# A message-passing layer on one core: rows scattered to three tables, a shorter first row group, and the last 500 nodes as two halves

## The chip, the core and the metric

The kernel runs on one core of one Trainium2 chip. The metric is the device time of one launch in microseconds (us). The engines are PE (TensorE), DVE (VectorE), ACT (ScalarE), POOL (GpSimd) and SP (SyncE, which here only issues DMAs). Each works through its own list of instructions in order; semaphores order them against each other and against the DMAs.

## The reference

One layer of a graph network over 12,500 nodes of 128 features and 400,000 edges whose destinations are sorted. What it computes, cut to the core:

```python
rbf = jnp.exp(-(distances[:, None] - centers) ** 2 / (2.0 * width * width))      # 50 centres, cutoff 10
cut = 0.5 * (jnp.cos(jnp.pi * distances / CUTOFF) + 1.0) * (distances <= CUTOFF)
W = (jax.nn.silu(rbf @ fw1 + fb1) @ fw2 + fb2) * cut[:, None]
messages = (h[src] @ pw + pb) * W
agg = jax.ops.segment_sum(messages, dst, num_segments=num_atoms)
y = h + (jax.nn.silu(agg @ mw1 + mb1) @ mw2 + mb2)
x = _layernorm(x + y)
```

An edge longer than 10 adds nothing. Of the 400,000 edges about 71,100 are near enough; both kernels keep those alone.

## The kernel before

**Compaction.** The edges lie as 640 rows of 625 columns, five row groups of 128 rows (one row per partition). For one row group DVE marks the far edges and counts them along the row (`drop_far`, L970 to L985), and then moves the near edges to the row's front in ten steps (`shift_by`, L990 to L998): step k moves by 2^k columns, with one bitwise-and for the mask and three predicated copies (of the remaining moves L996, the distances and the ids L998). `pair_up` (L1003, L1004) writes distance and id side by side into 640 slots, and the whole 640 KB go to the DRAM table `pair_rows` (SP L385; for group 0 POOL L584).

**Tiles.** The near edges, read as one list, are 564 tiles of 128 edges: 141 macros of 4 tiles, 36 units of 4 macros, and five tile groups beginning at tiles 0, 96, 208, 320 and 436. For tile group k each of 128 partitions has to find its 128 edges. PE sums the counts to the end of every row (`spread_ends` L769, taken by `take_ends` L1016), the ends go to DRAM (SP L390), DVE finds the row in which its tile begins (`find_rows` L1021 to L1025), POOL fetches the ends of four rows around it (`gather_quad` L561), DVE makes three addresses (`address_pieces` L1030 to L1038) and checks them (L1043 to L1055), POOL gathers three pieces (`gather_pieces` L569), and DVE puts them together (`select_pieces` L1061 to L1068). The distances go to DRAM (SP L395; group 0 POOL L588). Then come the tables by tile: source nodes (`tables_src`, turned by PE and taken L1080), the cosine cutoff (L1084 to L1106), destinations and windows (to L1137). For k > 0 all this is spread over the macros of the group ahead: step n is done at macro `GROUP_STARTS[k - 1] / 4 - 3 + n`, with the `N_...` numbers saying which step is which.

**Start.** x is projected in 25 slices of 512 nodes: PE turns (L753) and projects (L761), ACT copies (bias L639, L634, L652), SP stores to `proj_rows` (L433) and loads the next x (L400). After the last slice ACT clears `agg` in five pieces (L664) and makes the first radial functions.

**Main loop.** `load_unit` (SP L402 to L407) broadcasts a unit's distances from DRAM to `dist_bc`, two DMAs to 64 partitions each; it waits for the squares of an earlier unit (L481). Once in four macros ACT makes `radial` (square L671, exp L674, each with a table load); for every macro PE multiplies (`first_layer` L789), ACT applies silu (L679), PE multiplies again (L795, L798), POOL gathers four tiles of projected source rows (L575), DVE multiplies the two (`message` L1177), PE sums by destination (L807) with a membership matrix of DVE (L1171), and DVE adds to `agg` (L1193).

**Nodes.** The nodes are 25 chunks of 512 (the last of 212). `NODE_AFTER` says after which macro a chunk is complete. Then PE multiplies (L820), ACT applies silu (L686), PE multiplies (L826, L829), DVE adds to x (`residual` L1201), takes means and variances (L1207, L1210), roots in batches (L1215 to L1223), ACT normalises (L695; the last chunk DVE L1232) and SP stores (L459). Where a chunk has 53 rows, its transfers are split into 48 and 5 rows (`parts_of`). The last three chunks are handled after the loop, in an order written out by hand.

Of the kernel before, what the change touches and what calls it, by code (L numbers as in the profile page):

```python
# [16 lines left out]
EDGE_COLS = 625  # L17
ROWS = EDGES // EDGE_COLS
ROW_GROUPS = ROWS // P
ROW_SLOTS = -(-EDGE_COLS // P) * P  # L20
STEPS = EDGE_COLS.bit_length()
# [5 lines left out]
NO_ROW = 1.0e6  # L27
# [14 lines left out]
UNITS = -(-TILES // UNIT)  # L42
SLOT_MACROS = 4
# [3 lines left out]
def group_of(m):  # L47
# [13 lines left out]
CHUNK_NODES = P * CHUNK  # L61
CHUNKS = -(-NODES // CHUNK_NODES)
# [3 lines left out]
NODE_AFTER = (30, 42, 51, 58, 65, 71, 76, 81, 86, 91, 95, 99, 103, 107, 111, 114, 118, 121, 125, 128, 131, 134,  # L66
              137, 139, 141)


ENDING = CHUNKS - 3  # L70


ROOTS = ((0, 4), (4, 8), (8, 12), (12, 16), (16, 20), (20, 22), (22, 24), (24, 25))
# [16 lines left out]

N_DROP, N_SHIFT0, N_PAIR = 0, 3, 3 + STEPS
N_SPREAD, N_ENDS, N_FIND, N_ADDRESS = 3, 5, 6, 9
N_SELECT, N_ANGLE, N_COSINE, N_ROWS, N_TABLES = 18, 19, 20, 21, 23
# [7 lines left out]
def chunk_nodes(i):  # L101

    n = min(CHUNK_NODES, NODES - i % CHUNKS * CHUNK_NODES)
    return n, n // CHUNK


def is_last(i):

    return i % CHUNKS == CHUNKS - 1


def parts_of(i):


    n = chunk_nodes(i)[1]
    return [(0, n)] if n % 16 == 0 else [(0, n // 16 * 16), (n // 16 * 16, n)]


def transfers(i):

    return sum(len(parts_of(j)) for j in range(i % RING, i + 1, RING))
# [11 lines left out]
def build(nc, x, src, dst, edge_weight, fw1, fb1, fw2, fb2, pw, pb, mw1, mb1, mw2, mb2, out):  # L133
    ctx = ExitStack()
    with ctx:
# [7 lines left out]
        pair_rows = nc.dram_tensor("pair_rows", (ROWS * ROW_SLOTS, 2), I32).ap()  # L143
        row_ends = nc.dram_tensor("row_ends", (ROWS + 8, 1), F32).ap()
        tile_dist = nc.dram_tensor("tile_dist", (UNITS * UNIT, P), F32).ap()

        pairs_of_row = pair_rows.rearrange("(r s) c -> r (s c)", s=ROW_SLOTS)
        ends_flat = row_ends.rearrange("r a -> a r")
        edge_tiles = [a.rearrange("(t s) -> t s", s=P) for a in (edge_weight, src, dst)]
        edge_rows = [a.rearrange("(r c) -> r c", c=EDGE_COLS) for a in (edge_weight, src, dst)]  # L150

        def rows_of(table, i):
            first, n = i % CHUNKS * CHUNK_NODES, chunk_nodes(i)[0]
            return table[first:first + n, :].rearrange("(p j) f -> p (j f)", j=CHUNK)
# [114 lines left out]
        def node_bank(i):  # L269

            return ps_rows if i % CHUNKS == CHUNKS - 2 else ps_node
# [103 lines left out]
        def _(sp):  # L375
# [38 lines left out]
            for i in range(2, RING):  # L414
                load_x(i, x_loaded)
# [976 lines left out]
```

## Time and profile before

| | us |
|---|---|
| median of 3 runs | 1001.81 |
| lowest and highest | 998.71 and 1011.26 |
| the profiled execution | 1007.06 |
| its span, first to last instruction | 1005.2 |

In the profiled execution PE is busy 64%, DVE and POOL 57% and ACT 35% of the span; the mean granted TensorE clock is 0.79 of full speed. All three runs and the profiled one are of the same kernel. What is said of stages below comes from the one profiled execution; 5.3 us lie between its time and the median.

### The profile page before, as it was taken

The numbers are of one execution on the slowest core, as the hardware profiler recorded it, in microseconds if no ns is written. First come the engines' busy times: TensorE is split into PE (matmuls) and PEld (weight loads), VectorE is DVE, ScalarE is ACT, GpSimd is POOL, SyncE is SP. The second block draws the span as 40 slices with busy tenths as digits, with TensorE's granted clock in tenths as the row PEclk, the third lists the DMA queues.
The fourth block names the chain that finished last, engine by engine and source line by source line (L and its number), as shares of the span: only waits on it lengthen the run. The fifth ranks groups of instructions, "written<-read, shape, count | busy, mean of one in ns | idle before, by whom it ended". The sixth has DMA issues, their size and how long they took to land.

```text
span 1005.2 us, 12094 instructions
## 1 busy us (share of the span) xinstructions
PE 644.0 (64%) x3572; PEld 548.8 (55%) x3572; DVE 576.6 (57%) x2138; ACT 356.4 (35%) x486; POOL 575.3 (57%) x639
## 2 busy tenths in 40 slices
PE   6845665666657578385737577585747558577574
PEld 5734554556546457274626566474646447456463
DVE  6766852657944556486537359762845344454447
ACT  5983122222223223232431533052333423343253
POOL 4056656667666566656565565566656465656640
PEclk9967777787877687777968778667878788778798
DMA  7951524321315322131424313133422342251112
GB/s 272 321 144 50 162 60 118 84 66 43 82 45 138 84 71 58 45 74 45 133 79 133 85 43 80 37 107 103 105 59 56 93 119 61 57 157 48 45 55 73
DMA packets 56911, 92.65 MB, mean 92 GB/s; under 512 B 12996, under 2 KB 32260, under 8 KB 56840
## 3 DMA queue, kind: packets, MB, share of 16 engines
q1 hardware_dynamic: 37576, 52.14, 17.8%
q0 software_dynamic: 19168, 39.68, 16.0%
q8 instruction: 30, 0.49, 0.2%
q14 instruction: 41, 0.34, 0.1%
q10 hardware_dynamic: 96, 0.00, 0.0%
HBM read 75.40 MB, written 16.37 MB: 91 GB/s over the span
## 4 chain that ended last, share of the span: by engine, by line
DVE 27%; PE 26%; another core or an unknown queue 24%; issue 12%; ACT 7%; DMA 2%; DVEq 1%; POOL 0%; SPq 0%; POOLq 0%
PE ps_w L798 7%; PE ps_sum L807 7%; PE ps_h L789 6%; DVE agg L1193 4%; DVE message L1177 4%; DVE near_dist L998 2%; DVE near_ids L998 2%; PE ps_w L795 2%; DVE move L996 2%; DVE member L1171 2%; PE ps_node L829 2%; ACT act_t L679 1%; PE ps_node L820 1%; ACT L679 1%
## 5 line engine op out<-in xcount | busy, mean ns | idle before, releaser
L575 POOL DMA_INDIRECT gathered<-proj_rows,src_tab x564 | 546.0, 968 | 329.6 <-DVE message L1177 169.0
L807 PE MATMUL ps_sum<-member,message 128*128 128x64 f32 x1128 | 184.1, 317 | 98.9 <-DVE message L1177 67.6
L1177 DVE TENSOR_TENSOR message<-ps_w,gathered 128x512 f32<-128x512 f32 x141 | 97.5, 691 | 260.5 <-remote 138.9
L807 PEld LDWEIGHTS ps_sum<-member,message 128*128 128x128 f32 x1128 | 175.6, 236 | 107.9 <-DVE message L1177 74.3
L679 ACT ACTIVATE act_t<-ps_h 128x512 f32<-128x512 f32 x141 | 81.7, 595 | 403.5 <-remote 200.9
L798 PEld LDWEIGHTS ps_w<-fw_sb,act_t 128*128 128x128 f32 x1128 | 186.8, 235 | 20.0 <-issue 5.1
L795 PE MATMUL ps_w<-bias_rhs,one_lanes 128*128 128x512 bf16 x141 | 65.2, 463 | 205.7 <-ACT act_t L679 149.4
L789 PE MATMUL ps_h<-rbf,fw_halves 128*128 128x256 f32 x564 | 181.4, 448 | 15.2 <-issue 15.1
L1193 DVE TENSOR_TENSOR agg<-agg,ps_sum 128x64 f32 x564 | 121.9, 216 | 118.3 <-remote 81.8
L798 PE MATMUL ps_w<-fw_sb,act_t 128*128 128x128 f32 x1128 | 184.7, 318 | 0.0
L1171 DVE TENSOR_SCALAR member<-iota_f,dst_tab,cut_tab 128x64 f32<-128x64 f32 x564 | 177.8, 325 | 0.9 <-issue 0.7
L795 PEld LDWEIGHTS ps_w<-bias_rhs,one_lanes 128*128 128x128 bf16 x141 | 14.9, 106 | 234.1 <-ACT act_t L679 165.6
L789 PEld LDWEIGHTS ps_h<-rbf,fw_halves 128*128 128x128 f32 x564 | 116.8, 226 | 44.0 <-issue 32.8
L686 ACT ACTIVATE node_act<-ps_node,mb_col 128x512 f32<-128x512 f32 (+1 forms) x24 | 16.2, 677 | 219.4 <-remote 114.8
L679 ACT ACT_TABLE_LOAD x36 | 46.2, 1283 | 0.7
L674 ACT ACT_TABLE_LOAD x35 | 44.9, 1283 | 0.6
L671 ACT ACTIVATE square<-dist_bc,rbf_shift,rbf_scale 128x1024 f32<-128x1024 f32 x36 | 44.4, 1232 | 0.0
L695 ACT ACTIVATE x_ring<-x_ring,shift,rstd 128x128 f32<-128x128 f32 x96 | 39.1, 483 | 4.6 <-DVEq L1225 4.6
L674 ACT ACTIVATE rbf<-square 128x1024 f32<-128x1024 f32 x36 | 38.0, 1057 | 0.4
L998 DVE COPY_PREDICATED near_dist<-moves_now,near_dist 128x624 f32<-128x624 int16 (+9 forms) x50 | 37.3, 747 | 0.2
L998 DVE COPY_PREDICATED near_ids<-moves_now,near_ids 128x624 int32<-128x624 int16 (+9 forms) x50 | 37.1, 743 | 0.0
L996 DVE COPY_PREDICATED move<-moves_now,move 128x624 int16<-128x624 int16 (+8 forms) x45 | 34.4, 764 | 1.5
(154 smaller groups left out, 490.2 us busy)
## 6 DMA issues: line engine op xcount, KB each, us to landing
dist_bc<-tile_dist SPq DMA_DIRECT2D x70, 256.0 KB
x_ring<-in_x SPq DMA_DIRECT2D x48, 256.0 KB, 4.7
gathered<-proj_rows,src_tab POOLq DMA_INDIRECT x564
proj_rows<-x_ring SPq DMA_DIRECT2D x24, 256.0 KB, 4.4
out_nodes<-x_ring SPq DMA_DIRECT2D x24, 256.0 KB
pair_rows<-pairs SPq DMA_DIRECT2D x4, 640.0 KB
near_dist<-in_edge_weight SPq DMA_DIRECT2D x5, 312.5 KB
src_in<-in_src SPq DMA_DIRECT2D x5, 312.5 KB
```

Of the source, the lines that this page charges most:

```text
L575: nc.gpsimd.indirect_dma_start(out=gathered[:, slot, :], out_offset=None, in_=proj, in_offset=bass.IndirectOffsetOnAxis(ap=table[:, c:c + ...
L674: nc.scalar.activation(rbf[:, parity, :, :], square[:, :], ACT.Exp, scale=-1.0 / (2.0 * WIDTH * WIDTH)).then_inc(p.rbf_ready, 1)
L679: nc.scalar.activation(act_t[:, parity, :], ps_h[parity][:, :], ACT.Silu).then_inc(p.act_ready, 1)
L789: last = nc.tensor.matmul(ps_h[n % 2][:, 256 * half:256 * half + 256], fw1_halves[:, half, :], rbf[:, parity, n % MACRO, :], start=True, s ...
L795: nc.tensor.matmul(ps_w[n % 2][:, :], one_lanes[:, 0:P], bias_rhs[:, FB2, :, :], start=True, stop=False, skip_group_check=True)
L798: last = nc.tensor.matmul(ps_w[n % 2][:, t * P:(t + 1) * P], act_t[:, n % 2, t * P:(t + 1) * P], fw2_sb[:, :], start=False, stop=True, ski ...
L807: last = nc.tensor.matmul(ps_sum[m % 2][:, WINDOW * t:WINDOW * (t + 1)], message[:, m % 2, t * P:(t + 1) * P], member[:, m % 2, t, :], sta ...
L996: step(V.copy_predicated(move[:, 0:keep], moves_now[:, s:EDGE_COLS], move[:, s:EDGE_COLS]))
L998: step(V.copy_predicated(kept[:, 0:keep], moves_now[:, s:EDGE_COLS], kept[:, s:EDGE_COLS]))
L1171: V.tensor_scalar(member[:, m % 2, t, :], iota_f[:, 0:WINDOW], dst_tab[k % 2][:, c:c + 1], cut_tab[k % 2][:, c:c + 1], ALU.is_equal, ALU.mult)
L1177: V.tensor_tensor(message[:, n % 2, :], ps_w[n % 2][:, :], gathered[:, MACRO * slot:MACRO * (slot + 1), :].rearrange("p t f -> p (t f)"), ...
L1193: V.tensor_tensor(agg[:, bass.ds(start, WINDOW)], agg[:, bass.ds(start, WINDOW)], ps_sum[m % 2][:, WINDOW * t:WINDOW * (t + 1)], ALU.add). ...
```

## The change

1. **Rows.** The five row groups have 509, 660, 660, 660 and 636 columns. Group 0 needs nine shifts, the others ten. Of a compacted row 144 slots (group 0) or 192 are kept; shifts of 256 and 512 move only those columns of distance and id. Slots beyond a row's count become 20.0 (far) and id 0.
2. **Three tables.** One indirect DMA of POOL scatters a row group's 128 compacted rows to their places in the list of near edges; row r goes to table r mod 3, so that neighbours don't overwrite each other. The tables are filled beforehand with 20.0 and 0: 128 tiles of each by POOL at the start, 438 of each by SP (`empty_rest`) behind `load_unit(2)`. A tile group's three pieces are then three plain loads (POOL for group 0, else SP `load_pieces` at step 15, which waits for the scatter), and DVE takes the or of three ids and the minimum of three distances. The row ends in DRAM, the quad gather, the search, the 15 piece gathers and the five stores of 640 KB go; PE sums starts with three one-column matmuls.
3. **Start.** On SP x(0), x(1) and the bias of the projection come first, then row group 0; row group 1 is loaded behind the whole projection; eight weight loads move to POOL; the first store of distances moves from POOL to SP behind the projection's last store; ACT clears `dist_bc`.
4. **Broadcasts.** `dist_bc` is loaded for 51 partitions of each half rather than 64.
5. **Nodes.** 24 chunks of 500 nodes (125 rows of 4) and two halves of 250 (125 rows of 2). Transfers of 125 rows go in one piece, the outputs of the last ones in 112 and 13 rows. Tile groups begin at 0, 88, 200, 316 and 436.
6. **End.** The last radial, of a unit with one macro, covers 256 columns and is made at macro 136 rather than 138. The residuals and statistics of chunks 22 and 23 are done before the last message (before: after it). The roots of both come behind that message, the halves 24 and 25 follow the last sum, and DVE normalises both; ACT alternates node silu and normalise.

The core of the diff:

```diff
-EDGE_COLS = 625
+ROW_COLS = (509, 660, 660, 660, 636)
+STEPS = [cols.bit_length() for cols in ROW_COLS]
+KEPT = (144, 192, 192, 192, 192)
-GROUP_STARTS = (0, 96, 208, 320, 436, TILES)
+GROUP_STARTS = (0, 88, 200, 316, 436, TILES)
...
-                    sp.dma_start(dist_bc[64 * half:64 * half + 64, parity, 0:macros, :],
-                                 v.rearrange("m t s -> m (t s)").partition_broadcast(64)).then_inc(loaded[parity], 16)
+                    sp.dma_start(dist_bc[64 * half:64 * half + RBF + 1, parity, 0:macros, :],
+                                 v.rearrange("m t s -> m (t s)").partition_broadcast(RBF + 1))\
+                      .then_inc(loaded[parity], 16)
...
+            def scatter_rows(g):
+                pool.wait_ge(addressed, g + 1)
+                pool.wait_ge(compacted, g + 1)
                 nc.gpsimd.indirect_dma_start(
-                    out=quad[:, :], out_offset=None, in_=row_ends,
-                    in_offset=bass.IndirectOffsetOnAxis(ap=row_at_i[:, 0:1], axis=0)).then_inc(quad_loaded, 16)
+                    out=slot_tables, out_offset=bass.IndirectOffsetOnAxis(ap=address_i[:, 0:1], axis=0),
+                    in_=pairs[:, 0:KEPT[g], :].rearrange("p s c -> p (s c)"), in_offset=None).then_inc(rows_stored, 16)
...
+            def load_pieces(k):
+                sp.wait_ge(rows_stored, 16 * (k + 1))
+                for c in range(THIRDS):
+                    sp.dma_start(pieces[c][:, :, :].rearrange("p s c -> p (s c)"),
+                                 table_part(c, GROUP_STARTS[k], P)).then_inc(pieces_loaded, 16)
...
             def shift_by(g, k):
-                s = 1 << k
-                keep = EDGE_COLS - s
+                s, cols = 1 << k, ROW_COLS[g]
+                if k >= STEPS[g]:
+                    return
+                keep = min(cols - s, KEPT[g]) if s >= 256 else cols - s
...
-                if m % MACRO == 2 and unit < UNITS:
-                    radial(main, unit, unit % 2, 32 * (unit // 2 + 1))
+                if unit < UNITS and m % MACRO == (2 if unit + 1 < UNITS else 0):
+                    radial(main, unit, unit % 2, 32 * (unit // 2 + 1), min(MACRO, MACROS - MACRO * unit))
...
+            residual(ENDING + 1)
+            statistics(ENDING + 1)
             messages(main, m, m, m % SLOT_MACROS, 64 * (m // SLOT_MACROS + 1))
-            residual(ENDING)
+            roots(ENDING, 2)
             for t in range(MACRO):
                 add_tile(m, t, starts[t])
-            statistics(ENDING)
-            residual(CHUNKS - 2)
-            statistics(CHUNKS - 2)
-            roots(ENDING, 2)
-            residual(CHUNKS - 1)
-            statistics(CHUNKS - 1)
-            roots(CHUNKS - 1, 1)
-            normalise(CHUNKS - 1)
+            residual(WHOLE_CHUNKS)
+            statistics(WHOLE_CHUNKS)
+            residual(WHOLE_CHUNKS + 1)
+            statistics(WHOLE_CHUNKS + 1)
+            roots(WHOLE_CHUNKS, 2)
+            normalise(WHOLE_CHUNKS)
+            normalise(WHOLE_CHUNKS + 1)
```

## Rows read from the trace of the kernel before

**Rows 1.** The page's busy time and its chain that ended last.
```profile
PE 644.0 (64%) x3572; PEld 548.8 (55%) x3572; DVE 576.6 (57%) x2138; ACT 356.4 (35%) x486; POOL 575.3 (57%) x639
DVE 27%; PE 26%; another core or an unknown queue 24%; issue 12%; ACT 7%; DMA 2%; DVEq 1%; POOL 0%; SPq 0%; POOLq 0%
```

**Rows 2.** Waits of all engines: waiting instruction, releaser, total us, times, longest.
```profile
ACT act_t L679 <- remote: 200.9, 27, 19.1
POOL gathered L575 <- DVE message L1177: 169.0, 54, 7.2
```

**Rows 3.** Timeline of macro 0 and around macro 134: start, duration, instruction, [idle before].
```profile
64.47 0.98 POOL L575 DMA_INDIRECT gathered<-proj_rows,src_tab  x1 [0.30 <-issue]
...
76.19 1.05 PE L798 MATMUL ps_w<-fw_sb,act_t 128*128 128x128 f32 x8
...
80.64 0.69 DVE L1177 TENSOR_TENSOR message<-ps_w,gathered 128x512 f32<-128x512 f32 x1 [8.14 <-remote]
...
936.96 0.89 PE L789 MATMUL ps_h<-rbf,fw_halves 128*128 128x256 f32 x3 [1.05 <-issue]
...
942.01 0.60 ACT L679 ACTIVATE act_t<-ps_h 128x512 f32<-128x512 f32 x1 [13.47 <-remote]
```

**Rows 4.** Timeline of two macros in which DVE also shifts a row group.
```profile
254.59 0.69 DVE L1177 TENSOR_TENSOR message<-ps_w,gathered 128x512 f32<-128x512 f32 x1
...
260.89 0.69 DVE L1177 TENSOR_TENSOR message<-ps_w,gathered 128x512 f32<-128x512 f32 x1
```

**Rows 5.** Groups of instructions of DVE and POOL: count | busy us, mean ns.
```profile
L998 DVE COPY_PREDICATED near_dist<-moves_now,near_dist 128x624 f32<-128x624 int16 (+9 forms) x50 | 37.3, 747 | 0.2
L1066 DVE COPY_PREDICATED piece<-from_next,piece 128x256 int32<-128x256 int32 x10 | 4.5, 448 | 0.3
L1022 DVE TENSOR_REDUCE row_at<-ended 128x1 f32<-128x128 f32 (+4 forms) x5 | 2.8, 553 | 0.2
L1003 DVE TENSOR_SCALAR pairs<-near_ids 128x640 int32<-128x640 int32 x5 | 2.4, 486 | 0.0
L1068 DVE SCALAR_TENSOR_TENSOR row_dist<-piece,row_a 128x128 f32<-128x128 f32 x5 | 1.5, 295 | 0.2
...
L569 POOL DMA_INDIRECT piece<-pair_rows,address_i x15 | 14.3, 952 | 19.0 <-issue 11.3 <-DMA pair_rows<-pairs 7.7
```

**Rows 6.** Timeline of the start, from the first pieces to the first radial.
```profile
54.66 0.48 DVE L1061 TENSOR_SCALAR from_next<-iota_f,splits 128x128 int32<-128x128 f32 x2 [10.26 <-DMA piece<-pair_rows,address_i]
...
55.99 4.57 ACT L664 ACTIVATE agg<-ones_cols 128x2560 f32<-128x2560 f32 x2 [1.41 <-issue]
...
59.05 1.34 SPq L406 DMA_DIRECT2D dist_bc<-tile_dist  x2
...
67.14 1.23 ACT L671 ACTIVATE square<-dist_bc,rbf_shift,rbf_scale 128x1024 f32<-128x1024 f32 x1
```

**Rows 7.** DMA queues: packets, MB, share of 16 engines; stage 25 to 50 us (last: clock, DMA share, GB/s).
```profile
q1 hardware_dynamic: 37576, 52.14, 17.8%
q8 instruction: 30, 0.49, 0.2%
...
25.00:50.00 25.00, 21.86 (x170) 19.19 (x170) 17.92 (x49) 23.09 (x44) 1.64 (x3) 1.00 0.95 325
```

**Rows 8.** One line's instructions: the broadcasts and their readers.
```profile
L406 SPq DMA_DIRECT2D dist_bc<-tile_dist x72: 477/606/917, 59.0 to 915.0; - x72
L671 ACT ACTIVATE square<-dist_bc,rbf_shift,rbf_scale x36: 1225/1230/1250, 67.1 to 972.1; 128x1024 f32<-128x1024 f32 x36
```

**Rows 9.** Timeline of the end: the last message, the last normalise and an earlier residual.
```profile
979.58 0.68 DVE L1201 SCALAR_TENSOR_TENSOR x_ring<-x_ring,ps_node 128x512 f32<-128x512 f32 x1
980.29 0.87 DVE L1207 BATCH_NORM_STATS2 stats<-x_ring 128x6 f32<-128x128 f32 x4
...
988.60 0.68 DVE L1177 TENSOR_TENSOR message<-ps_w,gathered 128x512 f32<-128x512 f32 x1
...
1000.89 1.11 DVE L1232 TENSOR_SCALAR x_ring<-x_ring,rstd,shift 53x128 f32<-53x128 f32 x4
```

More of the change, by code:

```diff
@@ L13 @@
 P = 128
-EDGE_COLS = 625
[L18 to L21, printed above, removed]
+ROW_COLS = (509, 660, 660, 660, 636)
+ROW_FIRST = [P * sum(ROW_COLS[:g]) for g in range(len(ROW_COLS))]
+MAX_COLS = max(ROW_COLS)
+ROW_GROUPS = len(ROW_COLS)
+STEPS = [cols.bit_length() for cols in ROW_COLS]
+KEPT = (144, 192, 192, 192, 192)
+MAX_KEPT = max(KEPT)
+THIRDS = 3
 ID_BITS = NODES.bit_length()
@@ L222, in build @@
+        pieces_f = [piece.bitcast(F32) for piece in pieces]
+        row_ids = sb("row_ids", [P, P], I32)
         row_dist = sb("row_dist", [P, P])
@@ L439, in _ @@
+            load_edges(1)
+            for i in range(SLICES - RING, SLICES):
+                sp.wait_ge(proj_stored[i % RING], 16 * slice_transfers(i))
             sp.sem_inc(proj_table, 1)
+            store_dist(0)
             def prepare(m):
@@ L691, in normalise @@
                 act.wait_ge(node_scaled, BATCH_OF[i] + 1 if i < CHUNKS else len(ROOTS) + i - CHUNKS + 1)
-                rows = chunk_nodes(i)[1]
-                for t in range(CHUNK):
-                    row = x_ring[0:rows, i % RING, t * P:(t + 1) * P]
-                    last = nc.scalar.activation(row, row, ACT.Identity, scale=rstd[0:rows, i % RING, t:t + 1],
-                                                bias=shift[0:rows, i % RING, t:t + 1])
+                for t in range(per_row(i)):
+                    row = chunk_rows(i)[:, t * P:(t + 1) * P]
+                    last = nc.scalar.activation(row, row, ACT.Identity, scale=rstd[0:CHUNK_ROWS, i % RING, t:t + 1],
+                                                bias=shift[0:CHUNK_ROWS, i % RING, t:t + 1])
                 last.then_inc(node_normed, 1)
@@ L716, in _ @@
                 nodes(m)
-            node_silu(CHUNKS - 2)
-            node_silu(CHUNKS - 1)
-            for i in range(ENDING, CHUNKS - 1):
-                normalise(i)
+            node_silu(ENDING + 1)
+            normalise(ENDING - 1)
+            node_silu(WHOLE_CHUNKS)
+            normalise(ENDING)
+            node_silu(WHOLE_CHUNKS + 1)
+            normalise(ENDING + 1)
             act.wait_ge(outside_ready, 1)
@@ L844, in _ @@
             pe.wait_ge(pw_loaded, 16)
[L845 removed]
+            for i in range(SLICES):
                 project(i)
[L847 removed]
+                if i + 2 < SLICES:
                     turn(i + 2)
@@ L997, in shift_by @@
-                for kept in (near_dist[:, g % 2, :], near_ids[:, :]):
-                    step(V.copy_predicated(kept[:, 0:keep], moves_now[:, s:EDGE_COLS], kept[:, s:EDGE_COLS]))
+                done(V.tensor_scalar(moves_now[:, 0:cols], move[:, 0:cols], s, None, ALU.bitwise_and))
+                if k + 1 < STEPS[g]:
+                    V.copy_predicated(move[:, 0:cols - s], moves_now[:, s:cols], move[:, s:cols])
+                V.copy_predicated(near_dist[:, g % 2, 0:keep], moves_now[:, s:s + keep], near_dist[:, g % 2, s:s + keep])
@@ L1000, in pair_up, with mark_kept @@
+                step(V.copy_predicated(near_ids[:, 0:keep], moves_now[:, s:s + keep], near_ids[:, s:s + keep]))
+            def mark_kept(g):
+                n = KEPT[g]
+                step(V.tensor_scalar(behind[:, 0:n], iota_f[:, 0:n], counts[:, g:g + 1], FAR, ALU.is_ge, ALU.mult))
+                step(V.tensor_scalar(within[:, 0:n], iota_f[:, 0:n], counts[:, g:g + 1], -1.0, ALU.is_lt, ALU.mult))
             def pair_up(g):
-                wait_stored(dve, first_rows_stored, rows_stored, g)
+                n = KEPT[g]
+                if g > 0:
+                    dve.wait_ge(rows_stored, 16 * g)
```

601 lines of the change are left out of this document (293 added, 308 removed).

## The prediction

> **What bounds the kernel now.** I read the page's shares first. No engine is full: PE is busy 64% of the span, DVE and POOL 57% each, and the chain that ended last is made of DVE 27%, PE 26% and 24% "another core or an unknown queue"; POOL has 0% of it [rows 1]. So time taken off POOL alone is worth nothing, and time taken off DVE is worth something only where DVE is the last to be ready.
>
> Next came the waits. POOL stands 169.0 us waiting until a message frees a gather buffer: it is ahead of DVE, not behind it. ACT stands 200.9 us in 27 waits before a silu, for which the trace names no instruction as releaser [rows 2]. The timeline shows what these are. The fourth gather of macro 0 was issued at 64.47 and PE's last product for it ended at 77.24, yet the message starts at 80.64; around macro 134 the product for a silu ended at 937.85 and the silu starts at 942.01 after 13.47 us of idleness [rows 3]. I call these the holds: the inputs seem to be there, and the release comes late. 24% of 1005.2 is 241 us, and nothing in the change aims at it.
>
> The third thing to see is a macro in which DVE prepares the next row group. The messages of 254.59 and 260.89 stand 6.30 us apart, and the second begins with no idle time in front of it [rows 4]. Here DVE is what sets the pace, and a microsecond of preparation less is a microsecond less.
>
> **Rows and tables, group by group.** The group rows give the costs of DVE [rows 5].
>
> - Shifts: a copy takes 0.747 us on average, 30 per group at most, so 22.4 us. The columns rise from 625 to 660 (5.6%), at most +1.25; for distance and id the step of 256 copies 192 columns instead of 369, and half of two such copies is about 0.4. Net +0.8.
> - Search for the row: the sum of 0.553 and two shorter instructions go: −1.1 (at most 3 × 0.553).
> - Putting pieces together: two masked copies of 0.448 and four instructions on 128 columns (0.295 by the row for one) make 2.1; four of 0.295 replace them: −0.9.
> - Pairing: two of 0.486 on 640 slots become two on 192 (about 0.3), and two of that size that mark the kept slots are new: +0.2.
> - Spreading the counts and copying the ends: two on 128 columns, at most 0.3 each, become a one-column copy: −0.5. Addresses: about four small instructions fewer, each below 0.295: −0.8 (0 to −1.2). The flags stay about as many: 0.
>
> Sum: −2.3 us of DVE per group. Four groups are prepared inside the loop, so −9.2. Where a hold lies in the same macro the saving vanishes into it, so I take about 60%: **−6**, with bounds 0 (all swallowed) and −10.
>
> POOL loses 12 piece gathers of 0.952 and their issue in the loop, and four fetches of row ends; it gains four scatters, which no row shows. I bound one by 0.952 (as an indirect load) and by ten times that. POOL's cover is its lead: the gathers of macro 0 were out 16 us before its message [rows 3], and 169.0 us of waiting lie behind it [rows 2]. Between the bounds it costs 0; if the cover were gone, it would be at most 9 us per group. The new chain is scatter, `load_pieces`, choice. DVE has the pairs at step 13 and chooses at step 17; POOL's scatter stands ahead of its gathers of step 18, which wait for the message of step 14 only (four buffers). So three macros of some 6 us [rows 4] lie between, 18 us for a scatter and a load, where DVE's whole wait for the first pieces, the store of 640 KB in it, was 10.26 [rows 6]. What is queued on SP behind that wait are the broadcasts, whose lead is large (below), and the outputs, which nobody waits for soon. I take 0; with the cover gone a few us per group, kept for the range.
>
> **The start.** Before, DVE waited 10.26 us for the first pieces, and the first gather could not go before 60.57 or so; but the first radial started at 67.14 straight behind the clearing of `agg`, which began at 55.99 [rows 6]. So the earlier tables of group 0 buy nothing: what sets the start is ACT, through the projection. Between 25 and 50 us the DMA engines are 95% busy at 325 GB/s, and ACT 23.09 of 25 us [rows 7]. The 640-KB store that disappears there is 2.0 us of that traffic, and row group 1 (three loads of 312.5 KB), moved behind it, 2.9; ACT can gain no more than its idle 1.9 us, and a little from the bias loaded earlier. So the ACT chain starts the first radial some 2 us earlier.
>
> Against this stand the broadcasts of 51 partitions. Before, the queue's 37576 packets took 17.8% of 16 engines' span, so 76 ns each [rows 7]; a unit's 512 packets of 1 KB (64 partitions, four runs, two halves) over 16 engines take 32 × 76 ns = 2.4 us, and, issued at 59.05, they are there well before 67.14 [rows 6]. Now there are 408 packets. No row shows how a row count that isn't a multiple of 16 is spread: over 16 engines it is 2 us, over one 31 us. With 5 us of room the first case costs 0 and the second some 25. I take 0, as the row of 64 partitions is nearest: start **−2**, bounds −2 and +24.
> The Trainium skill ("DMA: Bandwidth & Descriptors", "Why a DMA increments its semaphore by 16 and not by 1") says that a transfer uses the largest number of engines up to 16 that divides its slowest dimension. By that rule 51 partitions go over 3 engines, and 136 packets of 76 ns make 10.3 us (an estimate); the sum for the start would be about +4 rather than −2. No run here shows it yet.
>
> In the loop the broadcasts are hidden either way. The last one is issued at 915.0 and the last square starts at 972.1, 57 us later [rows 8].
>
> **The end.** The last message starts at 988.60 and the span ends at 1005.2, so 16.6 us lie behind it; the last normalise of DVE alone starts at 1000.89 and takes 1.11 [rows 9]. In the new order two whole chunks' residuals and statistics (0.68 and 0.87, with 0.38 or so for the averages: 2 us each [rows 9]) leave this tail, and one more small residual and four short normalise instructions join it. Following the new order from the message on: roots 1.8, sums to 3.7, then the last half's product, silu, product and residual to about 6.1, statistics to 6.7, roots to 8.5, both halves normalised by 9.6, and the output some 3.2 as now (1005.2 less 1002.0): about 13 instead of 16.6. But 2 to 4 us of the work now stand in front of the last message, where DVE is busy. The last radial on a quarter of the columns saves three quarters of 1.23 on ACT [rows 6], twice with its exp, off the path or on it. Net **−1**, bounds −4 and +2.
>
> Chunks of 500 nodes cost one more residual and node product in all, off the loop's path: 0.
>
> **The sum.** −6 − 2 − 1 = −9 on the profiled execution's 1007.06, that is 998. I take 2 off the gain for the one cost that is sure to lie somewhere in the start (SP has more issues between the projection's last store and the first broadcast): −7. The profiled execution stands 5.3 above the median of the runs shown; on the median's scale the forecast is 1001.81 − 7 = **995**.
>
> **Rivals.**
>
> - *Holds shrink with the traffic.* If the late releases are code or semaphore traffic queued behind data packets (the instruction queue has 30 packets, about as many as ACT has holds, 27 [rows 2, 7]; this is only a likeness of counts), less data shortens them. 72 broadcasts less 52 KB each (3.7 MB) and 3.2 MB of row stores are gone, some 2 MB of table filling and scatters come: 9% of the 52.14 MB of that queue [rows 7]. 9% of 241 us is −22, with the rest **about 975**. For it: the holds' size. Against it: they occur in quiet stages too, and the last lines of the loop show them with POOL idle.
> - *POOL was the pace after all.* Sixteen indirect loads and their waits less, some 30 to 40 us: **962**. Against it: 0% of the chain and 169.0 us of waiting on messages [rows 1, 2].
> - *Nothing moves.* DVE's saving disappears in holds and the start and end cancel: **1001**. For it: holds in most macros.
> - *The broadcasts use few engines.* Three, say: 408 packets of 76 ns [rows 7] are 10.3 us a unit, the first radial waits about 4 us, the second unit lands 10 us later still, while the first four macros need no second unit: start +4 to +6 rather than −2, so **1002**. For it: the row count is odd. Against it: no row shows it. (The Trainium skill's rule above gives just this number of engines.)
> - *Slower.* The broadcasts go over one engine or two. Place: the wait of the first two squares. Price: 16 to 31 us per unit, two units in a row before the loop runs on its lead, so +20 to +45, **about 1030**. It decides as soon as a unit takes longer than the 5 us of room plus the four macros that the first unit covers (some 25 us). Against it: 57 us of lead afterwards, so it is paid once.
>
> **Chances.** Forecast (985 to 1000) 0.40, holds shrink 0.18, POOL 0.04, nothing moves 0.15, three engines 0.15, slower 0.08. A difference of 2% (20 us: below 982 or above 1022) is about what a measurement of this kernel can tell from no change. Below 982 lie the holds' case and POOL's, and a little of the forecast's lower end: 0.24. Above lies the one- or two-engine case and a little of phases that fall badly: 0.09. Between them 0.67. For the range I leave out POOL's case, the upper half of the slower one and the lowest part of the holds' case: 972 to 1014. The forecast's own range is 985 to 1000.
>
> **What would show it.** Start: the first square at 65, not 67.14, and no wait on `dist_bc`; a wait there speaks for few engines, and its length says how few. Loop: macros with shifts about 0.3 us shorter where DVE has no idle time, POOL's wait on messages longer than 169.0 (by what it no longer does), no wait of DVE at the choice of pieces. End: 13 us from last message to end. ACT's unnamed waits near 200.9; if they fall by a tenth or more while the shift macros keep their length, the holds' case is it. The forecast is wrong if DVE waits for pieces, if SP's wait for a scatter holds up a broadcast, or if the holds move by more than the rest together.

## The result and the profile after

The kernel after takes 963.02 us (median of ten runs, 954.52 to 966.01), the kernel before beside it 1004.3 (ten runs, 998.71 to 1012.91). The ratio is 0.9568, 95% interval 0.953 to 0.9607: faster by 41.3 us, where −7 was forecast. The profiled execution took 961.65, its span is 959.9. Medians here and below are over all runs of a kernel; ratios and intervals leave out runs more than 1.5% slower than its fastest.

The page after, busy time and the chain that ended last (to compare with [rows 1]):

```profile
PE 638.6 (67%) x3595; PEld 543.8 (57%) x3595; DVE 558.7 (58%) x2086; ACT 357.6 (37%) x488; POOL 574.2 (60%) x637
...
another core or an unknown queue 26%; PE 22%; DVE 18%; ACT 15%; issue 14%; DMA 3%; DVEq 1%; SPq 0%
```

The waits after, as in [rows 2]:

```profile
ACT act_t L715 <- remote: 221.3, 35, 15.1
DVE message L1226 <- remote: 155.1, 40, 8.3
POOL gathered L608 <- DVE message L1226: 148.7, 53, 6.8
```

DVE lost 17.9 us of work, POOL 1.1 on balance. POOL still has 0% of the chain, and the unnamed waits have grown, though 41 us are gone. Nothing here says where they went. The groups of POOL by line do (busy us, mean ns | idle before and what ended it); its gathers are the 564 indirect loads of projected source rows. Before:

```profile
L575 POOL DMA_INDIRECT gathered<-proj_rows,src_tab x564 | 546.0, 968 | 329.6 <-DVE message L1177 169.0 <-issue 157.5 <-DVEq L1081 3.0
...
L561 POOL DMA_INDIRECT quad<-row_ends,row_at_i x5 | 4.9, 971 | 18.8 <-DVEq L1026 16.0 <-DMA row_ends<-ends 2.8
```

After:

```profile
L608 POOL DMA_INDIRECT gathered<-proj_rows,src_tab x564 | 553.9, 982 | 329.3 <-issue 165.8 <-DVE message L1226 148.7 <-SPq L471 14.8
L603 POOL DMA_INDIRECT slot_tables<-pairs,address_i x5 | 5.1, 1017 | 15.3 <-DVEq L1075 14.1 <-issue 1.2
```

With the pieces of [rows 5], POOL spent 4.9 + 18.8 + 14.3 + 19.0 = 57.0 us off its gathers before, and 5.1 + 15.3 = 20.4 after. The difference, 36.6, is near the gain; the experiments ask how much of the gain it is.

The start (timeline):

```profile
59.35 13.29 SPq L446 DMA_DIRECT2D dist_bc<-tile_dist  x6
...
68.76 1.24 ACT L707 ACTIVATE square<-dist_bc,rbf_shift,rbf_scale 128x1024 f32<-128x1024 f32 x1 [2.72 <-DMA dist_bc<-tile_dist]
...
76.79 0.69 DVE L1226 TENSOR_TENSOR message<-ps_w,gathered 128x512 f32<-128x512 f32 x1 [9.73 <-PE ps_w L839]
```

The end:

```profile
943.87 0.66 DVE L1226 TENSOR_TENSOR message<-ps_w,gathered 128x512 f32<-128x512 f32 x1
...
954.16 1.11 DVE L1280 TENSOR_SCALAR x_ring<-x_ring,rstd,shift 125x128 f32<-125x128 f32 x4
```

From 80.64 [rows 3] to 76.79 the first message came 3.9 us earlier; from the last message to the end it is 16.0 us, where it was 16.6 [rows 9]. So some 37 of the 41 us lie in the loop.

### The profile page after: what moved, and what is told of

The parts are those of the page before. It is cut to its first block, busy times and chain, and to the rows that moved or that the text cites. A ratio compares the mean times of both kernels' runs of the same rounds, so it can differ in the third digit from the quotient of the medians.

```text
span 959.9 us, 12075 instructions
## 1 busy us (share of the span) xinstructions
PE 638.6 (67%) x3595; PEld 543.8 (57%) x3595; DVE 558.7 (58%) x2086; ACT 357.6 (37%) x488; POOL 574.2 (60%) x637
## 3 DMA queue, kind: packets, MB, share of 16 engines
q1 hardware_dynamic: 33752, 48.47, 15.6%
## 4 chain that ended last, share of the span: by engine, by line
another core or an unknown queue 26%; PE 22%; DVE 18%; ACT 15%; issue 14%; DMA 3%; DVEq 1%; SPq 0%
PE ps_sum L848 6%; PE ps_w L839 6%; PE ps_h L830 5%; DVE agg L1242 4%; ACT act_t L715 3%; DVE message L1226 3%; ACT L710 2%; ACT L715 2%; ACT square L707 2%; ACT rbf L710 2%; DVE near_dist L1059 2%; PE ps_w L836 2%; DVE near_ids L1060 2%; PE ps_node L861 2%
## 5 line engine op out<-in xcount | busy, mean ns | idle before, releaser
L608 POOL DMA_INDIRECT gathered<-proj_rows,src_tab x564 | 553.9, 982 | 329.3 <-issue 165.8
L848 PEld LDWEIGHTS ps_sum<-member,message 128*128 128x128 f32 x1128 | 172.5, 233 | 82.3 <-DVE message L1226 64.3
L715 ACT ACTIVATE act_t<-ps_h 128x512 f32<-128x512 f32 x141 | 82.1, 595 | 361.7 <-remote 221.3
L830 PE MATMUL ps_h<-rbf,fw_halves 128*128 128x256 f32 x564 | 177.4, 440 | 26.2 <-issue 26.0
L722 ACT ACTIVATE node_act<-ps_node,mb_col 128x500 f32<-128x500 f32 (+1 forms) x25 | 16.7, 669 | 208.8 <-remote 108.3
L707 ACT ACTIVATE square<-dist_bc,rbf_shift,rbf_scale 128x1024 f32<-128x1024 f32 (+1 forms) x36 | 43.8, 1217 | 3.5 <-DMA dist_bc<-tile_dist 3.5
L730 ACT ACTIVATE x_ring<-x_ring,shift,rstd 125x128 f32<-125x128 f32 x96 | 39.3, 483 | 5.1 <-DVEq L1274 5.1
L710 ACT ACTIVATE rbf<-square 128x1024 f32<-128x1024 f32 (+1 forms) x36 | 37.4, 1039 | 0.4
L861 PE MATMUL ps_node<-agg,mw_sb 128*128 128x500 f32 (+1 forms) x50 | 34.0, 769 | 3.6 <-DVE x_ring L1249 2.0
L1059 DVE COPY_PREDICATED near_dist<-moves_now,near_dist 128x628 f32<-128x628 int16 (+25 forms) x49 | 36.1, 738 | 0.2
L1060 DVE COPY_PREDICATED near_ids<-moves_now,near_ids 128x628 int32<-128x628 int16 (+25 forms) x49 | 35.6, 727 | 0.0
```

Source lines behind the costliest of these rows:

```text
L608: nc.gpsimd.indirect_dma_start(out=gathered[:, slot, :], out_offset=None, in_=proj, in_offset=bass.IndirectOffsetOnAxis(ap=table[:, c:c + ...
L707: nc.scalar.activation(square[:, 0:n], dist_bc[:, parity, 0:macros, :].rearrange("p m s -> p (m s)"), ACT.Square, bias=rbf_shift[:, 0:1], ...
L710: nc.scalar.activation(rbf[:, parity, 0:macros, :].rearrange("p m s -> p (m s)"), square[:, 0:n], ACT.Exp, scale=-1.0 / (2.0 * WIDTH * WID ...
L715: nc.scalar.activation(act_t[:, parity, :], ps_h[parity][:, :], ACT.Silu).then_inc(p.act_ready, 1)
L830: last = nc.tensor.matmul(ps_h[n % 2][:, 256 * half:256 * half + 256], fw1_halves[:, half, :], rbf[:, parity, n % MACRO, :], start=True, s ...
L848: last = nc.tensor.matmul(ps_sum[m % 2][:, WINDOW * t:WINDOW * (t + 1)], message[:, m % 2, t * P:(t + 1) * P], member[:, m % 2, t, :], sta ...
```

## The experiments

All ratios are against the kernel before on the same chip, with the 95% interval.

**Is it the preparation of the row groups?** Both kernels without it: the steps of groups 1 to 4 go from SP, POOL, PE and DVE, and every macro reads group 0's tables and distances, so the output is another.

```diff
-                for k in range(1, GROUPS):
+                for k in range(1, 1):
...
-    return k, MACRO * m - GROUP_STARTS[k]
+    return 0, MACRO * m - GROUP_STARTS[k]
```

> The kernel before without the preparation of tile groups 1 to 4 (on all engines, with its DMAs): every tile group uses the tables and distances of group 0, so the output is another; start, loop, nodes and end are as they were. Theory C (the gain lies in the preparation): the kernel after, treated in the same way (next run), comes to the same time less the few us of start, node order and end that are left, so the two differ by 5 to 15 us. If the gain lies outside the preparation, they differ by about 40. The time itself: the preparation's DVE work is some 180 us of 908, mostly in the shadow; 900 to 960.

> The kernel after without the preparation of tile groups 1 to 4, as the run before (tables and distances of group 0 for every group, so another output). Theory C: 5 to 15 us below that run; gain outside the preparation: about 40 below it.

> The kernel after, unchanged, on the chip of these runs, so that they have it beside them: 955 to 970, or 0.957 of the kernel before.

Measured: 962.87 (e9: 0.9623, 0.9523 to 0.9724) and 949.42 (e10: 0.9446, 0.936 to 0.9533); the kernel after beside them 961.45 (e12: 0.9552, 0.9435 to 0.967), the kernel before 1003.88. So by the medians preparing costs the kernel before 41.0 us and the kernel after 12.0: 29 of the gain are in the preparation, 13.5 outside it. By the ratios the two costs are 38 and 11 us, with some 10 and 15 either way. The page's busy time of the kernel after without it:

```profile
PE 629.1 (66%) x3555; PEld 539.0 (57%) x3555; DVE 406.5 (43%) x1690; ACT 357.2 (38%) x488; POOL 552.7 (58%) x633
```

And with it:

```profile
PE 648.6 (68%) x3595; PEld 550.4 (57%) x3595; DVE 561.1 (59%) x2086; ACT 358.0 (37%) x488; POOL 574.0 (60%) x637
```

154.6 us of DVE's work are gone for 12.0 us of time: most of DVE's work is not what the loop waits for.

**DVE or POOL?** First 40 spare DVE operations (19.5 us) beside the shifts, then sixteen spare indirect loads on POOL, each of 128 rows, four per group.

```diff
+                if 4 <= n < 9:
+                    for _ in range(2):
+                        done(V.tensor_scalar(dropped[:, 0:625], ones_cols[:, 0:625], 1.0, None, ALU.mult))
```

> The kernel after, with two spare DVE instructions on 128x625 f32 (about 0.5 us each) on top of each of the shifts of steps 4 to 8: 40 instructions, some 21 us of DVE in all. It measures what a microsecond of DVE costs in the macros with shifts. Theory C (DVE's sum is on the path there): 963 becomes 978 to 988. If PE's late releases swallow it: 963 to 968. If they multiply it, as theory D has it: over 990.

Measured: 979.08, on a chip on which the kernel before took 1025.4: ratio 0.9597 (0.95 to 0.9694), against 0.9568 of the kernel after. That is 3 us for 19.5, with 11 either way: zero lies within the interval, the full 19.5 does not.

```diff
+                    if n == 10:
+                        spare_gather(k, 1)
                     if n == N_PAIR + 5:
                         scatter_rows(k)
+                        spare_gather(k, 3)
```

> The kernel after with the four spare indirect loads of POOL per group again, but the three of step 18 behind the scatter and without a wait between them, so that SP's loads of the pieces, which wait for the scatter, and the broadcasts behind them on SP are not held up. If the 20 us that the earlier run lost against its neighbours came from SP's queue (a radial waited 11.35 us for a broadcast there): 963 to 968. If POOL's issues as such set the pace: 978 or more.

Measured: 983.12 (0.979, 0.9692 to 0.9888), 21.7 more than the kernel after beside it (by the ratios 24, with 15 either way). Its POOL groups:

```profile
L621 POOL DMA_INDIRECT spare<-proj_rows,src_tab x16 | 16.0, 1002 | 4.9 <-issue 4.9
L605 POOL DMA_INDIRECT slot_tables<-pairs,address_i x5 | 5.1, 1022 | 16.8 <-DVEq L1092 15.6 <-issue 1.2
```

16.0 + 4.9 = 20.9 us of POOL make 21.7 us of time, although POOL waits 149.8 us for messages in this run too. An earlier form, in which each load waited for the last and three stood ahead of the scatter, also held up SP's load of the pieces and with it a broadcast, so it did not tell one cause from another:

> The kernel after, with one spare indirect load of POOL at its step 10 and three at step 18 of each row group, as the kernel before issued them (into a tile that nobody reads). Theory P (POOL's issues set the pace of the loop): about 5 us and the landings for each of four groups come back, 963 becomes 983 or more. Theories C (DVE's part) and D: unchanged, 960 to 966.

Measured: 992.64 (0.9714, 0.9629 to 0.9799). By the ratios that is 15 us more than the kernel after (0.9714 − 0.9568, of 1025.4), with 10 either way. Here the spare loads hold POOL for 15.6 us of work and 17.3 of waiting, mostly for one another's landing: 32.9 us, of which about half came through.

**Is it POOL's lead?** POOL may gather four macros ahead of the message. If its extra work costs because this lead runs out, eight slots for the gathered rows should absorb it.

```diff
-SLOT_MACROS = 4
+SLOT_MACROS = 8
```

> The kernel after with eight macro slots for the gathered rows in place of four: POOL may issue up to eight macros ahead of the message, 32 gathers in place of 16; nothing else changes. Theory A (POOL's issues cost because its lead of four macros is used up around each scatter, and the messages then wait for gathers): a longer lead lets POOL refill while it would wait for messages (148.7 us in the kernel after), so the time falls, by 5 to 20 us, to 941 to 956. Theory B (POOL's issues cost because they delay something else, the descriptors or the transfers of the gathers themselves, or because its own rate sets the loop): a longer lead changes nothing, 958 to 966.

> The kernel before with eight macro slots for the gathered rows in place of four. Theory A (lead): POOL's twelve piece gathers and four quad waits, some 38 us in all, are absorbed by the longer lead, and the kernel before comes down from 1004 to 975 to 990 without any other change. Theory B (rate, or something that the issues delay): no change, 998 to 1008.

> The kernel after with eight slots and with the sixteen spare indirect loads on POOL of the run e11, three behind each scatter and one eight macros ahead of it, each 128 rows of 512 bytes that nobody reads. With four slots these cost 22 us. Theory A (lead): with eight slots they cost under 8 us against the run with eight slots alone. Theory B (rate): they cost 18 to 26 us as before.

Measured: 1028.16 (1.0225, 1.0169 to 1.0281), 1142.26 (1.1381, 1.1305 to 1.1456) and 1052.48 (1.0428, 1.0349 to 1.0508). Both theories missed: the longer lead makes both kernels slower. POOL's groups say why. The kernel after with eight slots:

```profile
L608 POOL DMA_INDIRECT gathered<-proj_rows,src_tab x564 | 550.3, 976 | 327.3 <-issue 165.3 <-DVE message L1226 128.4 <-DVEq L1131 19.6
L603 POOL DMA_INDIRECT slot_tables<-pairs,address_i x5 | 5.1, 1015 | 68.2 <-DVEq L1075 68.2
```

The kernel before with eight:

```profile
L575 POOL DMA_INDIRECT gathered<-proj_rows,src_tab x564 | 539.6, 957 | 293.9 <-issue 161.0 <-DVE message L1177 116.5 <-DVEq L1081 16.4
L569 POOL DMA_INDIRECT piece<-pair_rows,address_i x15 | 14.3, 951 | 99.7 <-issue 54.5 <-DMA pair_rows<-pairs 45.3
L561 POOL DMA_INDIRECT quad<-row_ends,row_at_i x5 | 4.9, 979 | 90.9 <-DVEq L1026 88.1 <-DMA row_ends<-ends 2.8
```

POOL's list is in order: further ahead, it reaches the scatter (before: the quad and the pieces) of step 18 when DVE is eight macros behind and the addresses aren't made. It stands there, 53 us more in the kernel after, some 153 more in the kernel before, with the gathers behind it. Most of the new waits comes through. With eight slots the sixteen loads cost some 20 us on top (1.0428 − 1.0225, of 1005; 10 either way), much as with four.

One table puts the median beside POOL's time off its gathers. This is the busy time of the scatters, quads, pieces and spare loads, the idle time before them, and the gathers' waits for DVE's tables, all from the rows of that run. What of it falls at the start, before the loop, is in each row:

| kernel | POOL off its gathers, us | median, us |
|---|---|---|
| after, no preparation | 16.6 | 949.42 |
| after (e12) | 21.4 | 961.45 |
| after, spare loads | 42.8 | 983.12 |
| after, eight slots | 92.9 | 1028.16 |
| before, no preparation | 15.9 | 962.87 |
| before | 60.0 | 1003.88 |
| before, eight slots | 226.2 | 1142.26 |

From the first to the fourth row 76.3 us of POOL make 78.7 of time; from the fifth to the sixth 44.1 make 41.0; from there to the last 166.2 make 137.2 (against the 1005.02 of the kernel before on that chip). Least well it fits the step from the first row to the second, 4.8 for 12.0; there the 564 gathers themselves also get longer, 536.5 to 553.6 us. They do in the first two steps too, by 13.8 and 12.2 us; with that counted, POOL's time goes into the total at 0.7 to 0.9, and at 0.55 in the small step. So most of it counts, but not to the microsecond.

Do the spare loads cost only because the other engines' preparation stands beside them? The same sixteen in the kernel without preparation (all macros read group 0's tables):

> The kernel after without the preparation of groups 1 to 4 (all macros read group 0's tables and distances, so the output is another), and with the sixteen spare indirect loads on POOL at the same macros as in e11: what POOL's issues cost when no other engine has extra work around them. Without them it ran 949.4. Theory A (POOL's lead is used up, whatever the others do): 965 to 973, the same 22 us. Theory C (the issues cost only because the preparation's blocks on the other engines stand beside them): 949 to 956.

Measured: 972.85 (0.9605, 0.9541 to 0.9668). By the ratios that is 16 us more than without the loads (0.9605 − 0.9446, of 1005), with about 11 either way: the loads cost time without the others' preparation too, though whether as much as beside it the interval leaves open.

**The issues or the transfers?** From the fifth macro on, the fourth gather is left out (e17: the first changed line, and DVE waits for three landings per macro, which is not shown), or fetches two rows in place of 128 (e18: the first changed line and the lines behind it); stale rows stand in the rest, so both outputs are others.

```diff
-                for t in range(MACRO):
+                for t in range(MACRO if m < SLOT_MACROS else MACRO - 1):
                     gather_tile(src_tab[k % 2], c + t, MACRO * (m % SLOT_MACROS) + t,
                                 main.gathered[m % SLOT_MACROS])
+                if m >= SLOT_MACROS:
+                    nc.gpsimd.indirect_dma_start(
+                        out=gathered[0:2, MACRO * (m % SLOT_MACROS) + 3, :], out_offset=None, in_=proj,
+                        in_offset=bass.IndirectOffsetOnAxis(ap=src_tab[k % 2][0:2, c + 3:c + 4], axis=0))\
+                      .then_inc(main.gathered[m % SLOT_MACROS], 16)
```

> The kernel after with three of the four gathers of a macro, from the fifth macro on: the fourth 128 rows of each macro are left as an earlier gather left them (so the output is another), every other instruction stays. 137 of the 564 indirect loads go, 1.25 us of POOL each with the gap behind it, 171 us. Theory S (POOL's time stands in the loop one for one, as the sixteen spare loads and the waits of the runs with eight slots came through at 0.9 to 1.05 us per us): the time falls by 100 us or more, to 790 to 860, until another engine bounds it (PE is busy for 638 us, DVE for 559). Theory N (POOL has its 150 us of waiting for messages and is no bound; the 22 us came from the place of the spare loads): 945 to 965.

> As e17, but the fourth indirect load of each macro stays on POOL and fetches two rows in place of 128 (so the output is another): the instructions on POOL are as many as in the kernel after, the bytes as few as in e17. Theory S (POOL's issues): as the kernel after, 945 to 965, if the load of two rows takes POOL as long as that of 128, and by the profile's shorter duration times 137 less if not. Theory T (the transfers, 64 KB each, are what costs): as e17, whatever POOL's instructions take.

Measured on one chip: 815.9 (0.7939, 0.7884 to 0.7994) and 975.87 (0.9526, 0.9487 to 0.9565). The short loads, of almost no bytes, leave the time about where the kernel after has it (0.9568, the intervals overlap); the missing ones take 160 us off. The row of the short loads:

```profile
L639 POOL DMA_INDIRECT gathered<-proj_rows,src_tab x137 | 121.1, 884 | 41.8 <-issue 41.8
```

121.1 + 41.8 = 162.9 us of POOL for 160.0 of time. And the waits, with the short loads:

```profile
ACT act_t L720 <- remote: 239.4, 34, 15.1
POOL gathered L608 <- DVE message L1231: 179.3, 61, 7.1
...
DVE message L1231 <- remote: 158.3, 37, 11.9
```

Without them:

```profile
POOL gathered L608 <- DVE message L1226: 188.1, 82, 6.5
...
ACT act_t L715 <- remote: 75.7, 18, 11.9
```

ACT's unnamed waits fall from 239 to 76 when POOL issues a quarter less. What I called the holds depends on POOL's loads, and not on their bytes. The Trainium skill ("Perfetto Trace Analysis", "What 'DMA-bound' means") says that a kernel can be bound by the sequencer that issues its DMAs, whose slices show the making of descriptors and not the movement of data. The trace agrees in that a load of two rows took POOL 884 ns and one of 128 rows 982. It differs in that the Trainium skill looks for a solid row of such slices, where POOL was busy 60% of the span.

**Smaller parts.** The broadcasts: 64 partitions in the kernel after, 51 in the kernel before.

```diff
-                    sp.dma_start(dist_bc[64 * half:64 * half + RBF + 1, parity, 0:macros, :],
+                    sp.dma_start(dist_bc[64 * half:64 * half + 64, parity, 0:macros, :],
```

> The kernel after with distances broadcast to 64 partitions of each half again. Theory B: most of the gain is lost, 980 to 1000. Theories A and C: 960 to 964, perhaps 3 us less at the start where the first broadcast is waited for.

> The kernel before with distances broadcast to 51 partitions of each half (and the clearing of the tile that this needs); nothing else. Theory B: 1004 becomes 965 to 985. Theories A and C: 1004 to 1010, by what the first broadcasts cost.

Measured: 965.76 (0.9632, 0.9566 to 0.9697) and 1004.15 (0.9997, 0.9965 to 1.0028): the time doesn't change. The start does, with 64 partitions:

```profile
65.28 1.22 ACT L707 ACTIVATE square<-dist_bc,rbf_shift,rbf_scale 128x1024 f32<-128x1024 f32 x1
...
73.36 0.69 DVE L1226 TENSOR_TENSOR message<-ps_w,gathered 128x512 f32<-128x512 f32 x1 [6.91 <-issue]
```

With 51 the first square waits 2.72 us for its broadcast, and 9.4 us lie between the first issue (59.35) and the square (68.76); with 64 it doesn't wait and comes at 65.28. The first message is 3.4 us earlier, and the total shows nothing of it.

The node order: `NODE_AFTER` shifted by one macro, so that node silus fall ahead of a radial (after) or no longer do (before).

```diff
-NODE_AFTER = (30, 41, 50, 57, 64, 70, 75, 80, 85, 90, 94, 98, 102, 106, 109, 113,
+NODE_AFTER = (30, 41, 51, 57, 64, 71, 76, 80, 85, 91, 95, 99, 103, 107, 111, 114,
```

> The kernel after, with the release numbers of ten node chunks moved by one so that, as in the kernel before, nine (not three) node silus stand on ACT directly ahead of a radial (macro 1 of a unit); nothing else. Theory A (the gain is that ACT seldom waits for a node product just ahead of a radial, 4.85 us that then follow the wait instead of lying in it): 963 becomes 970 to 980, with several idle stretches of PE above 9 us again. Theory B (less broadcast and store traffic shortens the late releases): unchanged, 961 to 965. Theory C (POOL's and DVE's preparation): unchanged.

> The kernel before, with eight node chunks released one macro later so that their silus stand behind a radial and its silu rather than directly ahead of one; nothing else. Theory A: 1004 becomes 988 to 996. Theories B and C: unchanged, 1002 to 1006.

Measured: 967.13 (0.9614, 0.9573 to 0.9655) and 997.35 (0.9926, 0.9884 to 0.9968). In the kernel before the place of the node work is worth 7 us (3 to 12), in the kernel after the intervals overlap.

The place of the address and check steps on DVE, moved from the shift of step 9 to steps 12 and 14 (before), or onto that shift (after, shown):

```diff
-                elif n == N_ADDRESS:
+                elif n == 9:
                     address_rows(k)
```

> The kernel before, with the addresses of the pieces taken at step 12 and their checks at step 14 of a row group's preparation, where DVE has little else, instead of both at step 9 on top of a whole shift; no instruction less. In the profile of before, the macro of step 9 lasts 12.4 to 15.0 us in all four groups, beside 4.5 to 6 for the shift macros next to it. Theory D (what counts is DVE's longest block between two messages, which at step 9 holds the adds and with them PE): four times 5 to 7 us, so 1004 becomes 976 to 986. Theory C (the sum of DVE's work counts, or POOL's): unchanged, 1001 to 1006.

> The kernel after, with the address and the check of the counts (the check twice) put on top of the shift of step 9, as the kernel before had it. About 1 us of DVE more per group than in the kernel after. Theory D: four times 5 to 7, so 963 becomes 983 to 991. Theory C: 963 to 967.

Measured: 1017.58 (0.9889, 0.9834 to 0.9943; the kernel before took 1025.4 there) and 971.67 (0.9463, 0.9369 to 0.9556). Moving them helps the kernel before by 11 us (6 to 17) and doesn't hurt the kernel after. POOL's time off its gathers is 59.1 us in that run of the kernel before, against 60.0: these 11 us are a cost of the preparation that POOL's count does not hold, and the kernel after does not show it.

## Why the prediction was wrong

**What bounds the kernel.** "Time taken off POOL alone is worth nothing" is the sentence that failed: 20.9 us of spare loads cost 21.7, and 162.9 us of loads taken away saved 160.0. It rested on 0% of the chain and on 169.0 us of waiting for messages [rows 1, 2]. Both remain in the kernels in which POOL's time costs about its length: 149.8 us of waiting with the spare loads, 188.1 with a quarter of the gathers gone. The waits were no slack. The 24% that the chain gave to an unknown queue was the place to look, and the forecast set it aside as holds at which nothing in the change aims.

**The loop, POOL's term.** Priced at 0, "its cover is its lead". There was no such cover: by the table the preparation held POOL for 44.1 us before (60.0 − 15.9) and 4.8 after, and the cost of the whole preparation went from 41.0 to 12.0, by 29 of the 41 us gained. The bound for the cover gone, 9 us per group, was a bound on the cost of a scatter, so it priced a loss; the 16 loads and waits that go were priced at nothing. The rival "POOL was the pace after all" named the mechanism and 962; the measurement is 963. Its chance was set at 0.04. That the number agrees to 1 us is luck: the rival put all of some 40 us on POOL, and the runs put 13.5 of the gain outside the preparation.

**The loop, DVE's term.** −6 for 9.2 us less work. "A microsecond of preparation less is a microsecond less" was read off one pair of macros [rows 4] and does not hold for the loop: 19.5 us more cost about 3 (at most 14), and 154.6 us less, with all the rest of the preparation, saved 12.0. By the first price DVE's 17.9 us less are worth about 3. Where the work stands can count for more than how much it is: moving two steps was worth 11 us in the kernel before.

**The start.** The first square was forecast at 65 and came at 68.76; the −2 was right for ACT (65.28 with 64 partitions) and the broadcasts took it away, as the rival of three engines had it (it gave a wait of about 4; 2.72 was measured). By the Trainium skill's rule ("DMA: Bandwidth & Descriptors", "Why a DMA increments its semaphore by 16 and not by 1") a unit should have taken 10.3 us, an estimate; the trace agrees, with 9.4 from issue to square. The prediction took 0. The total does not show this price: neither kernel's time moves with the broadcasts beyond its interval (3 us either way before, 8 after).

**The end.** −1 forecast, −0.6 measured, with the last normalise 11.4 us behind the last message (954.16 + 1.11 − 943.87) rather than 9.6.

**Nodes.** Priced at 0; moving the node work off the radials is worth some 7 us in the kernel before. That it makes up the 13.5 us outside the preparation, with 3.9 of the start and 0.6 of the end, is a sum of medians with wide intervals, not shown; the start's part may not reach the total at all.

**Holds that shrink with the traffic** fell: the short fourth gather takes 8.8 MB away, and the time and ACT's unnamed waits (221.3 and 239.4) do not fall.

**Open.** By what way an issue of POOL delays a product of PE is not settled. The gathers issued ahead of the stall at 299 us in the run with eight slots had all ended on the DMA engines by 300 to 310 us, where the share is 0, yet the message of 340.75 (last section), whose rows were among them, waited for an unnamed release. So the rows themselves weren't late. The trace of the kernel after shows an order in time (timeline):

```profile
514.75 0.95 POOL L608 DMA_INDIRECT gathered<-proj_rows,src_tab  x1 [0.31 <-issue]
...
518.03 0.60 ACT L715 ACTIVATE act_t<-ps_h 128x512 f32<-128x512 f32 x1 [13.92 <-remote]
518.13 0.69 DVE L1226 TENSOR_TENSOR message<-ps_w,gathered 128x512 f32<-128x512 f32 x1 [0.67 <-remote]
...
519.10 0.95 POOL L608 DMA_INDIRECT gathered<-proj_rows,src_tab  x1 [3.40 <-DVE message L1226]
```

The load of 514.75 is the last of twelve that POOL issued back to back, and PE's last product had ended at 510.88. Only when POOL has stopped do the silu and the message start, and the message lets POOL go on. Between 80 and 930 us POOL pauses like this (0.45 us and more between loads) for 19% of the time, yet 30 of ACT's 37 unnamed waits of over 2.5 us end in the pauses (28 of 39 in e12), those 30 at most 2.6 us after the last load. DVE's adds are the exception, 11 of 13 such waits end while POOL issues. So POOL's waits for messages look like the end of a hold that its own loads bring about, and not like slack; this is read from two traces, and no run tested it. Nor does any run take the sixteen loads out of the kernel before itself: that they are most of the 29 us is inferred from the kernels around it, and the 11 us of DVE's two steps may be a part of the 29.

## What to carry to other kernels

An engine's waits on its consumer aren't proof of slack, least of all where much of the chain goes to an unknown queue: add a few spare instructions of each engine to a kernel and see which of them cost their full length. Where that was POOL with indirect loads, as here, what counted was the number of loads and much of the waiting in POOL's own list, not bytes. A longer lead brought POOL sooner to a DMA that had to wait, and cost time; that such a DMA should stand as late in the list as its reader allows follows from this, but was not tried.

## What the runs showed that was not expected

A longer lead of gathers makes a kernel slower, by 65 us and by 137. How it goes is seen in the run with eight slots around one scatter (timeline):

```profile
311.06 1.01 POOL L603 DMA_INDIRECT slot_tables<-pairs,address_i  x1 [11.94 <-DVEq L1075]
...
316.78 0.69 DVE L1226 TENSOR_TENSOR message<-ps_w,gathered 128x512 f32<-128x512 f32 x1 [2.19 <-PE ps_w L839]
...
340.75 0.69 DVE L1226 TENSOR_TENSOR message<-ps_w,gathered 128x512 f32<-128x512 f32 x1 [15.98 <-remote]
```

The stretches around it (us, then PE, PEld, DVE, ACT and POOL busy, granted clock, DMA share, GB/s):

```profile
300.00:305.00 5.00, 4.71 (x33) 4.12 (x33) 4.89 (x19) 0.60 (x1) 0.00 (x0) 1.00 0.01 2
305.00:310.00 5.00, 4.16 (x25) 3.02 (x24) 4.82 (x20) 1.24 (x3) 0.00 (x0) 1.00 0.00 0
...
320.00:325.00 5.00, 1.30 (x8) 0.84 (x7) 1.51 (x8) 0.00 (x0) 3.78 (x5) 0.88 0.39 108
...
330.00:335.00 5.00, 0.00 (x0) 0.00 (x0) 0.00 (x0) 0.00 (x0) 3.79 (x4) 0.50 0.20 52
335.00:340.00 5.00, 0.00 (x0) 0.00 (x0) 0.00 (x0) 0.00 (x0) 3.80 (x4) 0.50 0.20 52
```

While POOL stands still, PE runs at the full clock, with messages 3.0 to 3.6 us apart; when POOL catches up with back-to-back issues, PE, DVE and ACT stop for ten microseconds and more, and the granted clock is 0.50, the lower of its two levels (1.2 of 2.4 GHz).

The second thing is in the mean granted clocks. The kernel after:

```profile
core 0: 959.9 us, clock 0.803
```

The run with the node order changed (e1), and its page's busy time:

```profile
core 0: 968.6 us, clock 0.664
PE 722.9 (75%) x3595; PEld 610.4 (63%) x3595; DVE 559.5 (58%) x2086; ACT 359.3 (37%) x488; POOL 573.1 (59%) x637
```

This one execution was granted 0.664 of the clock and took 970.55 us; the other three of the same kernel were granted 0.796 to 0.802 and took 966.3 to 967.79. PE was busy 84 us longer than in the kernel after (722.9 against 638.6), and the time is some 4 us longer than in its neighbours. So a slower PE cost next to nothing here, which fits a loop that waits for POOL.
